# A decoder layer on eight cores: 12 of 32 probability pairs transposed by VectorE and a round trip through HBM in place of TensorE

**Trace summary.** One profiled execution on the slowest core, in us unless ns is written; L12 is line 12 of the kernel. 1 busy time (PEld: TensorE's weight loads), 2 busy tenths in 40 slices (PEclk: granted clock), 3 DMA queues, 4 the chain that ended last, 5 costly groups with the idle time before them and its releaser, 6 DMA issues.

```text
span 257.1 us, 6134 instructions; the slowest of 8 cores (255.8 to 257.1 us)
## 1 busy us (share of the span) xinstructions
PE 244.1 (95%) x2090; PEld 218.3 (85%) x2090; DVE 207.7 (81%) x740; ACT 188.1 (73%) x533; POOL 48.1 (19%) x76
## 2 busy tenths in 40 slices
PE   8799989999999999999999999999999999989891
PEld 8588778979789888899888898899899989979890
DVE  3397589687679899977989999877869968986893
ACT  3699999989999979975658886763687255465270
POOL 2000010126200000062000111411243221244340
PEclk9999999999999999999999999999999999999997
DMA  6986506200024100002000000010200010000011
GB/s 128 320 268 125 169 7 179 96 1 4 0 64 135 46 3 4 0 3 54 0 3 1 3 0 1 3 43 1 57 1 0 3 41 3 0 0 3 4 41 46
DMA packets 5648, 11.93 MB, mean 46 GB/s; under 512 B 752, under 2 KB 1904, under 8 KB 5616
## 3 DMA queue, kind: packets, MB, share of 16 engines
q1 hardware_dynamic: 5616, 11.51, 15.7%
HBM read 10.46 MB, written 1.05 MB: 45 GB/s over the span
## 4 chain that ended last, share of the span: by engine, by line
PE 62%; DVE 16%; ACT 9%; issue 5%; POOL 3%; DMA 2%; SPq 0%; POOLq 0%; DVEq 0%; ACTq 0%
PE gen L607 14%; PE gen L624 12%; PE s_ps L846 8%; PE s_ps L624 6%; PE z_ps L893 5%; PE pt_ps L870 3%; ACT SM L1271 3%; DMA QX<-in_wk 2%; PE pt_ps L871 2%; PE z_ps L895 2%; PE pt_ps L875 2%; PE gen L780 2%; PE gen L790 2%; PE gen L794 1%; DVE rows L1705 1%
## 5 line engine op out<-in xcount | busy, mean ns | idle before, releaser
L1271 ACT ACTIVATE SM<-SM,least 128x128 f32<-128x128 f32 (+1 forms) x128 | 56.8, 453 | 2.2 <-DVE least L1872 2.1
L1872 DVE CUSTOM_DVE_ANT_0 SM<-s_ps,causal 128x128 f32<-128x128 f32 (+1 forms) x128 | 38.1, 352 | 8.6 <-PE pt_ps L875 3.7
L1886 DVE TENSOR_SCALAR SM<-SM,total 128x256 f32<-128x256 f32 (+1 forms) x128 | 32.8, 320 | 1.1
L1163 ACT ACTIVATE PT<-pt_ps 128x512 f32<-128x512 f32 (+1 forms) x64 | 28.6, 486 | 1.5 <-PE pt_ps L871 1.2
L1271 ACT ACTIVATION_READ_ACCUMULATOR SM<-SM,least 128x1 f32 x128 | 25.3, 198 | 0.0
L846 PE MATMUL s_ps<-KT,QT 64*128 64x256 f32 (+1 forms) x256 | 25.3, 337 | 0.0
L2287 POOL TENSOR_TENSOR H_lo<-gated,H_hi 128x256 fp32r<-128x256 f32 x18 | 13.3, 746 | 51.9 <-ACT H_hi L1163 51.9
L893 PE MATMUL z_ps<-PT,Vt 128*64 128x256 f32 x128 | 21.0, 398 | 1.2 <-DVE Z_lo L1895 1.2
L846 PEld LDWEIGHTS s_ps<-KT,QT 64*128 64x128 f32 x256 | 18.2, 187 | 3.2 <-issue 1.8
L1163 ACT ACTIVATE Z_hi<-z_ps 128x512 fp32r<-128x512 f32 x16 | 9.5, 593 | 12.3 <-PE s_ps L624 5.4
L2336 POOL TENSOR_TENSOR xTs_lo<-xT_in,xTs_hi 128x512 fp32r<-128x512 f32 x3 | 3.9, 1290 | 74.0 <-ACT xTs_hi L1163 74.0
(11 more groups left out here) (299 smaller groups left out, 763.9 us busy)
## 6 DMA issues: line engine op xcount, KB each, us to landing
xT_in<-in_xT SPq DMA_DIRECT2D x4, 256.0 KB, 4.5
x_in<-in_x SPq DMA_DIRECT2D x4, 256.0 KB, 3.3
out<-rows SPq DMA_DIRECT2D x3, 256.0 KB, 2.0
SX<-in_wq SPq DMA_DIRECT2D x1, 512.0 KB, 7.5
rows<-in_wv SPq DMA_DIRECT2D x1, 512.0 KB, 8.6
xwk<-in_xwkv SPq DMA_DIRECT2D x1, 512.0 KB, 10.2
QX<-in_xwkv SPq DMA_DIRECT2D x1, 512.0 KB, 7.3
QP<-in_xwq SPq DMA_DIRECT2D x1, 512.0 KB, 5.0
```

The lines of the kernel that those rows point to most:

```text
L1163: return act.activation(o, i, ACT.Copy)
L1271: ins = act.activation(part, part, ACT.Exp, scale=-1.0, bias=least[:, i % 4, n:n + 1], accum_out=total[:, i % 4, n:n + 1])
L1872: ins = dve.tensor_tensor_reduce(SM[:, i % 4, at:at + keys], s_ps[bank][:, col:col + keys], causal[:, S - keys:S], -SCALE, -3 * NEG, ALU.a ...
L1886: ins = dve.tensor_scalar(part, part, total[:, i % 4, n:n + 1], None, ALU.mult)
```

**Starting point.**

| quantity | before |
|---|---|
| time, median of 3 runs (lowest to highest) | 259.77 us (259.52 to 260.11) |
| the profiled execution's span, slowest core (core 0) | 257.1 us |
| spans of the eight cores | 255.8 to 257.1 us |
| mean granted TensorE clock of core 0 | 0.993 |
| busy: TensorE, VectorE, ScalarE, GpSimd | 244.1, 207.7, 188.1, 48.1 us |
| start of the first and the last `transposed` (L870) | 18.2 and 198.3 us |
| 16 DMA engines, `hardware_dynamic` queue | 15.7% of the span, 5616 packets, 11.51 MB |
| largest share of the chain that ended last | TensorE 62%, VectorE 16%, ScalarE 9% |

**Computes.**

```python
x = layernorm(x + self_attention(x))     # 16 heads of 64, 8 groups of keys and values, causal, S = 256
x = layernorm(x + cross_attention(x))    # 8 heads, at most 5 of 77 context rows per query
x = layernorm(x + ffn(x))                # 256 -> 768 gated -> 256, integer weights

# the part that the change touches, per sequence:
scores = einsum('bqgre,bkge->bgrqk', q, k) / sqrt(64)
scores = where(causal_mask, -1e6, scores)
probs  = softmax(scores, axis=-1)
z      = einsum('bgrqk,bkge->bqgre', probs, v)
```

**Modification.** For 12 pairs of batches 2 and 3 TensorE transposes nothing. Their SM buffer has another layout, ScalarE scales them (`scaled`), VectorE transposes each 32x32 block in place (`turned`), three DMAs store the pair (384 KB) to a slot in HBM, and four DMAs fetch it into PT with the blocks exchanged. `masked`, `exps` and `values` read and write these pairs through strided views. The lists of calls of all engines are in another order, also in batches 0 and 1, and three calls of `warm` stand elsewhere. One `first_root` is added at the end of ScalarE's list.

```diff
+TURNED = ((2, 2), (2, 3), (2, 4), (2, 6), (2, 7), (3, 0), (3, 1), (3, 2), (3, 4), (3, 5), (3, 6), (3, 7))
+SLOTS = 4
+PLAIN = tuple((b, i) for b in range(BATCHES) for i in range(8) if (b, i) not in TURNED)
...
+        BLOCKS = PAIR // P
+        Q = P // 4
+        turned_hbm = nc.dram_tensor("turned", [SLOTS, 4, Q, 4, BLOCKS * Q], F32)
+
+
+        def part_of(batch, i, n, head, at, keys):
+            sm = SM[:, i % 4, :]
+            if (batch, i) not in TURNED:
+                return sm[:, at:at + keys]
+            own = sm[:, 0:2 * P] if keys == P else sm[:, 2 * P:PAIR]
+            return own.rearrange("p (m h b) -> p h m b", h=2, b=Q)[:, head, :, :]
+
+
+        def like_part(view, batch, i):
+            return view.rearrange("p (m b) -> p m b", b=Q) if (batch, i) in TURNED else view
+
+
+        def nth_plain(batch, i):
+            return sum((a, n) < (batch, i) for a, n in PLAIN)
+
+
+        def nth_turned(batch, i):
+            return TURNED.index((batch, i))
+
+
...
+            def turned(batch, i):
+                n = nth_turned(batch, i)
+                slot = n % SLOTS
+                sp.wait_ge(p_turned.sem, n + 1)
+                if n >= SLOTS:
+                    sp.wait_ge(turned_back[slot].sem, turned_back[slot].at(n // SLOTS, 0))
+                rows, run = turned_hbm[slot].rearrange("i b j f -> (i b) j f"), 2 * Q
+                for k in range(3):
+                    sp.dma_start(rows[:, :, k * run:(k + 1) * run],
+                                 SM[:, i % 4, k * S:(k + 1) * S].rearrange("p (j f) -> p j f", j=4))\
+                        .then_inc(turned_out[slot].sem, 16)
+
+
+            def fetched(batch, i):
+                n = nth_turned(batch, i)
+                slot = n % SLOTS
+                sp.wait_ge(turned_out[slot].sem, turned_out[slot].at(n // SLOTS, 3))
+                sp.wait_ge(z_full.sem, z_full.at(batch, i - 1))
+                for j in range(4):
+                    sp.dma_start(PT[j * Q:(j + 1) * Q, i % 2, :].rearrange("b (i f) -> b i f", i=4),
+                                 turned_hbm[slot][:, :, j, :].rearrange("i b f -> b i f"))\
+                        .then_inc(turned_back[slot].sem, 16)
+
...
+                if b == 2:
+                    turned(2, 2)
+                    fetched(2, 2)
+                    turned(2, 3)
+                    fetched(2, 3)
+                if b == 3:
+                    turned(3, 5)
...
+                if b == 2:
+                    turned(2, 4)
+                    fetched(2, 4)
+                    turned(2, 6)
+                    fetched(2, 6)
+                    turned(2, 7)
+                    fetched(2, 7)
+                    turned(3, 0)
+                    fetched(3, 0)
+                    turned(3, 1)
+                    fetched(3, 1)
+                    turned(3, 2)
+                    fetched(3, 2)
+                    turned(3, 4)
+                if b == 3:
+                    fetched(3, 4)
+                    fetched(3, 5)
+                    turned(3, 6)
+                    turned(3, 7)
+                    fetched(3, 6)
+                    fetched(3, 7)
...
                     if not it.at(batch):
                         return
                     batch = b - it.LAG[batch]
-                    pe.wait_ge(p_ready.sem, p_ready.at(batch, i + 1))
+                    n = nth_plain(batch, i)
+                    pe.wait_ge(p_ready.sem, n + 1)
                     sm = SM[:, i % 4, :]
-                    pe.wait_ge(pt_ready.sem, pt_ready.at(batch, 2 * i))
+                    pe.wait_ge(pt_ready.sem, 2 * n)
                     for h in range(2):
                         pe.transpose(pt_ps[0][:, h * S:h * S + P], sm[:, h * P:(h + 1) * P], ident[:, :])
                         ins = pe.transpose(pt_ps[0][:, h * S + P:(h + 1) * S],
...
                     if not it.at(batch):
                         return
                     batch = b - it.LAG[batch]
-                    pe.wait_ge(pt_ready.sem, pt_ready.at(batch, 2 * i + 2))
+                    if (batch, i) in TURNED:
+                        n = nth_turned(batch, i)
+                        pe.wait_ge(turned_back[n % SLOTS].sem, turned_back[n % SLOTS].at(n // SLOTS, 4))
+                    else:
+                        pe.wait_ge(pt_ready.sem, 2 * nth_plain(batch, i) + 2)
                     pe.wait_ge(z_low.sem, z_low.at(batch, i // 2))
                     if i == 0:
                         inputs(it, "aV0", "aV1")
@@ -890,10 +979,13 @@
                     for h in range(2):
                         v = slice((i // 2 * 2 + h) * E, (i // 2 * 2 + h + 1) * E)
                         rows = slice(h * E, (h + 1) * E)
-                        pe.matmul(z_ps[rows, at:at + S], Vt[:, 0, v], PT[:, i % 2, h * S:(h + 1) * S],
-                                  start=True, stop=False)
-                        ins = pe.matmul(z_ps[rows, at + P:at + S], Vt[:, 1, v],
-                                        PT[:, i % 2, 2 * S + h * P:2 * S + (h + 1) * P], start=False, stop=True)
+                        if (batch, i) in TURNED:
+                            blocks = PT[:, i % 2, :].rearrange("p (i n a) -> p n i a", i=4, n=BLOCKS)
+                            early, late = blocks[:, h:T + h + 1:T, :, :], blocks[:, 2 * T + h, :, :]
+                        else:
+                            early, late = PT[:, i % 2, h * S:(h + 1) * S], PT[:, i % 2, 2 * S + h * P:2 * S + (h + 1) * P]
+                        pe.matmul(z_ps[rows, at:at + S], Vt[:, 0, v], early, start=True, stop=False)
+                        ins = pe.matmul(z_ps[rows, at + P:at + S], Vt[:, 1, v], late, start=False, stop=True)
                     ins.then_inc(z_full.sem, 1)
 
 
...
             t2.values("o", 7)
             t2.transposed("a", 0)
             t2.fill("aV0")
-            t2.fill("aQ2")
             t2.fill("aV1")
+            t2.scores(2)
+            t1.fill("oT200")
+            t1.fill("oT210")
             t2.transposed("a", 1)
-            t1.fill("oT200")
             t1.fill("oT201")
-            t2.scores(2)
-            t1.fill("oT210")
             t1.fill("oT211")
             t2.values("a", 0)
-            t2.values("a", 1)
             t1.fill("oXPV0")
             t1.fill("oXPV1")
             t2.scores(3)
-            t2.transposed("a", 2)
+            t2.fill("oXV")
             t2.fill("fXOUT")
-            t2.transposed("a", 3)
             t2.fill("oOUT0")
             t2.fill("oOUT1")
-            t2.fill("oXV")
             t2.fill("nK0")
+            t2.fill("nQ0")
             t3.fill("aK1")
-            t2.fill("nQ0")
+            t2.values("a", 1)
+            t2.fill("oT10")
+            t2.fill("oT11")
+            t3.scores(0)
+            t1.fill("oEXACT")
...
                     act.wait_ge(s_masked.sem, after(MASKED, (b, i, h)))
                     for n, (head, at, keys) in enumerate(PARTS):
                         if head == h:
-                            part = SM[:, i % 4, at:at + keys]
+                            part = part_of(b, i, n, head, at, keys)
                             ins = act.activation(part, part, ACT.Exp, scale=-1.0, bias=least[:, i % 4, n:n + 1],
                                                  accum_out=total[:, i % 4, n:n + 1])
                     ins.then_inc(exp_done.sem, 1)
 
 
+                def scaled(i):
+                    act.wait_ge(total_ready.sem, total_ready.at(b, i + 1))
+                    for n, (head, at, keys) in enumerate(PARTS):
+                        part = part_of(b, i, n, head, at, keys)
+                        ins = act.activation(part, part, ACT.Copy, scale=total[:, i % 4, n:n + 1])
+                    ins.then_inc(p_scaled.sem, 1)
+
+
                 def probs_out(batch, i, half):
                     if not it.at(batch):
                         return
                     batch = b - it.LAG[batch]
-                    act.wait_ge(pt_full.sem, pt_full.at(batch, 2 * i + half + 1))
+                    act.wait_ge(pt_full.sem, 2 * nth_plain(batch, i) + half + 1)
                     act.wait_ge(z_full.sem, z_full.at(batch, i - 1))
                     if half:
                         copy(PT[:, i % 2, 2 * S:PAIR], pt_ps[1][:, 0:2 * P]).then_inc(pt_ready.sem, 1)
...
                 def masked(i, h):
                     if not it.this:
                         return
-                    dve.wait_ge(pt_full.sem, pt_full.at(b, 2 * i - 6))
+                    was = (b, i - 4) if i >= 4 else (b - 1, i + 4)
+                    if was in TURNED:
+                        n = nth_turned(*was)
+                        dve.wait_ge(turned_out[n % SLOTS].sem, turned_out[n % SLOTS].at(n // SLOTS, 3))
+                    elif was in PLAIN:
+                        dve.wait_ge(pt_full.sem, 2 * nth_plain(*was) + 2)
                     dve.wait_ge(s_full.sem, s_full.at(b, 2 * (i // 2) + 2))
                     stand_alone()
```

(190 more changed lines are left out.)

590 lines of the change are left out of this document (269 added, 321 removed), and 76 rows, old and new, of tables (EXPS, GEN_ITEMS, MASKED).

**Outcome.** The edit cost 2.0% of the run time.

| quantity | before | after |
|---|---|---|
| time, median of 5 runs (lowest to highest) | 259.52 us (258.87 to 260.11) | 266.35 us (263.42 to 267.71) |
| ratio of after to before, 95% interval | | 1.0197 (1.0143 to 1.0252), so some 5 us |
| the profiled execution's own time | | 263.42 us |
| its span on the slowest core (spans of the eight) | 257.1 us (255.8 to 257.1) | 261.6 us (257.8 to 261.6) |
| spans of single cores over several executions: median, lowest to highest | 256.1 (255.3 to 257.4) | 260.5 (257.4 to 264.6) |

The change makes the kernel slower; the time lies above the range that was predicted.

A forecast was written before the change was run, and what follows sets the result against it. The prediction took TensorE to bound the kernel where the change acts: 259.8 less 9.7 us for twelve removed transposes, plus 3 us for waits, held buffers and VectorE's pace, gives 253.1 us, range 249.0 to 259.5 us.

The forecast's parts named there:

- Where the change acts the kernel is bound by TensorE: In two stretches of batch 2, TensorE sets the pace, busy 30.00 and 29.67 of 30 us.
- twelve are removed, which is 12 x 0.81 = 9.7 us of the path: On TensorE, one `transposed` holds the engine 0.81 us; removing twelve takes 9.7 us off the path.
- its 3 us: Charge for waits for late pairs, SM buffers held longer, and TensorE's gain lost where VectorE sets the pace: 3 us.
- The other engines about break even: VectorE swaps four 1.01 us scalings for a transpose about as long; ScalarE, with room, gains some 4 us in all.
- Most trips just fit: On SyncE's queue each pair has 8.3 us for a trip estimated at 6 to 10 us.
- The rival, a trip of 10 us that fills the queue: On SyncE's queue, trips need 120 us for 91, half of excess hidden: 264.6 us; chance of slower by over 0.2%: 0.16.

The follow-up runs named there:

- the new start: Kernel before with the changed kernel's call order up to batch 2's first `values`: ratio 1.0404; reverse, changed kernel with old order up to there: 1.0269.

**Why the prediction was wrong.**

The prediction was 253.1 us, from 259.8 less 9.7 for TensorE's transposes, plus 3 for the trips and for what VectorE's pace takes back. The kernel measured 266.35 us, 2% slower by the ratio (1.0143 to 1.0252).

The main cause of the slowdown is the round trips through HBM, given out one after another on SyncE's queue. Without the transfers, and with three operations of GpSimd pulled apart, the median span of cores 0 to 3 of one chip was 255.6 us against 256.2 before. With the transfers alone put back it was 259.2 us, and the slowest of the four cores went from 256.9 to 261.2 us in the mean. The gain that should have paid for this was missing: TensorE's transposes turned out to be worth little.

There is a second cost, and it sets the time as soon as the first is smaller. The new order puts GpSimd's three operations back to back beside VectorE's scalings of probabilities: with only the transfers left out the kernel still took 1.0168 of the time before, and with the operations apart as well the loss was gone. The two costs do not add up. With the trips kept, cores 0 to 3 had a median of 260.4 us and a slowest of 261.8 us with the operations back to back, and 259.2 and 261.2 us with them apart, on another chip. In the profiled execution of the changed kernel no core was struck by the worst case below. So what the second cost adds to the changed kernel is about 1 us by these numbers, and not measured on one chip.

Step by step:

- "Where the change acts the kernel is bound by TensorE" was right as to its busy time (30.00 and 29.67 of 30 us), and wrong as a promise of what its work is worth. VectorE was busy 28.2 of 30 us in the second of these stretches.
- **The step that failed is "twelve are removed, which is 12 x 0.81 = 9.7 us of the path".** It is too large in two ways. The 0.81 us of one set of transposes on the chain is not what its removal takes off: in the changed kernel without its transfers TensorE was busy for 237.2 to 239.0 us on cores 0 to 3, against 244.1 to 245.3 us before, so some 7 us less. And of that only a part shortens the kernel. With two small products in place of the six transposes of each pair and nothing added, TensorE was busy for 4 us less and a core's span fell by 2.25 us; VectorE stayed at 30.15 of 32 us busy and its part of the chain of waits from 128 to 204 us grew from 11 us (18 on another core) to 37 us. The gain of the whole transposes was not isolated; with the whole time of the two small products, 12 x 0.24 us, added it would be some 5 us, an estimate. The prediction named the effect of VectorE's pace and put it, with two others, into its 3 us; what is missing from the 9.7 us is alone more than that.
- "The other engines about break even" held in size. VectorE's transpose takes 0.963 us where four scalings took 1.01 us, and ScalarE gained 17.8 us of scalings, 1.5 us a pair, against the estimate of 1.3.
- "Most trips just fit" into 8.3 us a pair was too kind. The pairs follow each other unevenly: in the densest stretch five pairs followed each other in 32.5 us (128.40 to 160.85), one of them 7.1 us after the last, and TensorE was busy only 26.36 of the 30 us from 130 to 160. The cost of the trips alone, 3.6 us on the median core, is above the 3 us charged for them and two other effects. When four pairs' stores were given out ahead of the fetch before them, the median core gained 2.6 us with GpSimd's operations back to back; with them apart the trips still cost 1.6 us after this edit. So about half of their cost is the order on the queue, and the rest was not taken apart.
- The rival, a trip of 10 us that fills the queue and 264.6 us in all, forecast about the right time by luck: a pair held the queue for 5.9 to 7.2 us in the dense stretch, less than the 8.3 us that each has on average, and the sum behind it kept the 9.7 us that failed.
- Missing from the sum altogether is what a new order of the lists does to engines off the path. GpSimd's three operations began at 47.0, 51.7 and 58.4 us on core 0 before. They now run for 5.4 us without a gap. With the transfers left out, three cores of the profiled execution had one pair's four scalings fall into just this time: they took 5.67 us instead of 1.01. TensorE then waited 3.86 us on one of these cores, and its granted clock was 0.82 and 0.75 in two stretches of 4 us. These three cores had spans of 260.3 to 261.4 us and the other five 255.0 to 257.1.
- Also missing is that the slowest of eight cores counts. The median core lost 4.4 us in its span and the slowest 5.7 us (257.1 to 262.8).

The sum as the runs have it, for the median core: 256.2 before, less 0.6 for the removed transposes, the scalings and transposes moved and the new order together (255.6 is what is left without trips and with the operations apart), plus 3.6 for the trips, plus 1.3 that remain, is the 260.5 us measured. The 1.3 is what is left between kernels on different chips, and was not isolated; the operations back to back are the likely part of it. The 0.6 was not taken apart either: two kernels that were to measure the new start alone had a stall of their own where the lists were joined.

Nor is it shown how the four scalings come to stand still on VectorE; what is shown is that they last as long as GpSimd's operations and that they end with them. The Trainium skill, page "SBUF — State Buffer", section "Who interferes with whom", has it that VectorE in a two-port mode and GpSimd lock each other out of a shared pair of SBUF ports for whole instructions, and that `tensor_scalar` can enter such a mode. The trace agrees, with 5.67 us for four of them beside 5.4 us of GpSimd's; it does not record which mode they ran in.

**What to carry to other kernels.**

Before work is taken off the busiest engine, look at the second busiest in the same stretch: with TensorE at 31.7 and VectorE at 30.2 of 32 us, taking 4 us of busy time off TensorE was worth 2.25 us, and the 9.7 us that the chain of waits gave for twelve transposes were not to be had. A round trip through HBM should have its next store issued ahead of the wait for the fetch: here that was worth 2.6 us of the median core's span. And when lists are reordered, look at what GpSimd now does beside VectorE's scalings from SBUF to SBUF, on every core, since one core that is struck can set the time.

**What the runs showed of the hardware.**

- Four fp32 scalings on VectorE, 128 partitions, SBUF to SBUF, took 1.01 us alone and up to 5.74 us while GpSimd added and subtracted tensors of 512 to 1024 columns; a single one took 342 ns by the median and up to 2426 ns.
- VectorE's transpose in 32x32 blocks of 128x768 fp32, in place, took 963 ns.
- A store of 128 KB or a fetch of 96 KB, most of the packets under 2 KB, landed in 2.7 us by the median (2.0 to 4.5 us). An issue held SyncE's queue for 0.64 us for a store and 0.43 us for a fetch, by the medians; a pair has seven.
- After TensorE had been busy for 1.51 of 4 us its granted clock was 0.75 in the next 4 us although it was busy throughout; after 2.17 of 4 us it was 0.57, and after 2.24 of 4 us on another core it was 1.00. Half speed, 1.2 GHz, is 0.50 in these columns.
